# Layer norm in three groups with statistics ahead, and edge rows loaded behind the gathers, in a graph and expert kernel

## The chip, the cores and the metric

One core of a Trainium2 chip runs the whole program. The metric is the device time of one launch in microseconds. Lower is better.

## What is computed

```python
def _layernorm(x, axis=-1, eps=1e-05):
    m = jnp.mean(x, axis=axis, keepdims=True)
    v = jnp.var(x, axis=axis, keepdims=True)
    return (x - m) / jnp.sqrt(v + eps)

# graph layer, on xl = _layernorm(x): 1250 nodes, 20000 edges sorted by dst, 512 columns
msg = jax.nn.relu(xl[src] + edge_attr)
agg = jax.ops.segment_sum(msg, dst, num_segments=1250)
h = xl + agg
h = jax.nn.relu(h @ W1 + b1) @ W2 + b2
h = xl + h
h = (h - h.mean(axis=0)) * jax.lax.rsqrt(h.var(axis=0) + 1e-5) * gamma + beta
x = x + h
# then a mixture of 8 experts, top 2, hidden width 1024, on _layernorm(x), added to x
```

All data are float32. The change touches what leads up to `msg` and the loads beside it.

## The kernel before

The 1250 nodes lie in ten tiles of 128 rows (NT = 10, the last with 98). The 20000 edges are cut into 40 steps of 512 edges (the last has 32); a step has J = 4 rows of edges on each partition, which is 1 MB of edge rows and, as four gathers of 128 rows each, 1 MB of gathered node rows. The program has four stages: the lead (load x, first layer norm, store the normed rows to the scratch tensor `xn_rows` in HBM), the edge stage, the two layers with the batch norm and the routing, and the experts. Every engine has its own hand-written list of instructions, and semaphores order them. Nothing plans the order: what stands in the source is what each engine does.

**The lead.** SyncE (SP) issues the loads of x, one a group of `GROUPS` (L264, L267). It then waits for the edge ids (L268) and issues the first slots of the ring of edge rows. VectorE (DVE) works through the groups in the loop at L671: `moments` (statistics, L656), `variances` (L661, L663), a wait for ScalarE's square root, `shifts` (L666, L667), and then the scaling of all tiles of the group but the first (L680). ScalarE (ACT) does the square root (L448), scales the group's first tile (L450) and issues the store of the group to `xn_rows` (L454, L456). `normed` is the wait for the scaled tiles of a group. TensorE (PE) waits on it before it transposes the tiles, and DVE before it copies them into the aggregate (L707). ACT copies the transposed tiles (L463) once all stores have landed (L458).

**The edge stage.** GpSimd (POOL) waits until all stores have landed (L369) and issues the gathers (L364): step after step, four each, into XRING = 5 slots. SP loads the edge rows into RING = 8 slots (`load_edges`, L271). The steps are taken at places 0 to 39, and place p uses slot p mod 8. The first AHEAD = 2 slots are loaded in the lead. Slot 2 waits for the stores, slot 3 for the gathers of place 0, and slots 4 to 7 wait for nothing more. From place 8 on a load waits on `s_step`, until PE has finished the place eight before. At each place ACT copies the gathered rows to PSUM (L472), DVE adds them to the edge rows (L724), ACT takes the relu (L478), DVE builds a one-hot matrix for the destination tile (L748), and PE multiplies it with the messages (L1140), 4 products in 8 rows of the trace for each tile of nodes that the step's edges reach. ACT copies place p+1 ahead of the relu of place p, so PE cannot start place p before the gathers of place p+1 have landed. L1144 is a tiny product that marks the end of a place on PE (`s_step`). Of the 40 places, 30 reach one tile, nine (5, 6, 7, 12, 18, 19, 23, 29, 30) reach two, and place 39 is the short one with a single product. That makes 48 full segments of 4 products and the short one.

Of the kernel before, what the change touches and what calls it, by code (L numbers as in the profile page):

```python
# [9 lines left out]
ALU = mybir.AluOpType  # L10
ACT = mybir.ActivationFunctionType
# [8 lines left out]
def gnn_moe_program(nc, x, src, dst, edge_attr, W1, b1, W2, b2, gamma, beta,  # L20
# [10 lines left out]
    NT = -(-N // P)  # L31
# [3 lines left out]
    J = 4  # L35
# [22 lines left out]
             for m in range(KD - 1)]  # L58
    TURNED = (3, 4, 7, 2)
    NOWHERE = 2048  # L60
    GROUPS = [(0, 3), (3, 6), (6, 9), (9, NT)]
    HALF = NT // 2
    GUC, DC = 4, 2
    PARTW = GUC + DC
# [15 lines left out]
    with ExitStack() as ctx:  # L80
# [151 lines left out]
        def xrows(ap, a, b):  # L232
            return ap[a * P:b * P, :].rearrange("(c p) d -> p c d", p=P)
# [19 lines left out]

        def normed(engine, g, b):

            engine.wait_ge(s_xna, g + 1)
            engine.wait_ge(s_xnv, b - (g + 1))


        @block.sync  # L260
        def _(sp):
            for g, (a, b) in enumerate(GROUPS):
                if b < NT:
                    sp.dma_start(x_sb[:, a:b, :], xrows(x, a, b)).then_inc(s_xin[g], 16)  # L264
                else:
                    sp.wait_ge(s_padx, 1)
                    sp.dma_start(x_sb[0:LASTN, NT - 1, :], x[(NT - 1) * P:N, :]).then_inc(s_xin[g], 16)  # L267
            sp.wait_ge(s_ids, 64)  # L268

            def load_edges(g, r):  # L270
                sp.dma_start(ea[:, r, :, :],  # L271
                             edge_attr[bass.ds(g * STEP, STEP), :].rearrange("(p j) d -> p j d", j=J)
                             ).then_inc(s_ea[r], 16)

            AHEAD = 2
            for r in range(RING):
                if r == AHEAD:
                    sp.wait_ge(s_xnd, 16 * len(GROUPS))
                elif r == AHEAD + 1:
                    sp.wait_ge(s_xg[0], 16 * J)  # L280
                load_edges(step(0, r), r)
            with sp.Fori(1, ROUNDS - 1) as i:
                for r in range(RING):
                    sp.wait_ge(s_step, i * RING - RING + (r + 1))
                    load_edges(step(i, r), r)
            for r in range(RING):
                g = step(ROUNDS - 1, r)
                sp.wait_ge(s_step, NSTEP - 2 * RING + (r + 1))
                if g < NFULL:
                    load_edges(g, r)  # L290
                else:
                    sp.dma_start(ea[0:TAILP, r, 0, :], edge_attr[g * STEP:E, :]).then_inc(s_ea[r], 16)


            for i, w in enumerate((W1, W2)):
                sp.wait_ge(s_step, NSTEP - RING + (i + 1))
                sp.dma_start(raw[:, i, :].rearrange("p (k d) -> p k d", k=KD), w.rearrange("(k p) d -> p k d", p=P)
                             ).then_inc(s_w12[i], 16)


            def load_gu(e, q):
                for half, w in enumerate((w_gate, w_up)):
                    sp.dma_start(raw[:, q % SRING, :].rearrange("p (k t c) -> p k t c", k=KD, t=2)[:, :, half, :],
                                 w[e, :, q * MPP * P:(q + 1) * MPP * P].rearrange("(k p) c -> p k c", p=P)
                                 ).then_inc(s_raw[q % SRING], 16)

            def load_dn(e, c):
                r = (GUC + c) % SRING
                kk = KH // DC
                for half in (0, 1):  # L310
                    k0 = c * kk + half * kk // 2
                    sp.dma_start(raw[:, r, half * H:(half + 1) * H].rearrange("p (k d) -> p k d", d=D),
                                 w_down[e, k0 * P:(k0 + kk // 2) * P, :].rearrange("(k p) d -> p k d", p=P)
                                 ).then_inc(s_raw[r], 16)

            sp.wait_ge(s_w12l, 2)
            load_gu(0, 1)
            sp.wait_ge(s_ul, NC * KD)
            load_gu(0, 2)
            sp.wait_ge(s_l1, NC * KD)  # L320
            load_gu(0, 0)
            sp.wait_ge(s_x1, NT)
            sp.dma_start(xrows(out, 0, NT - 1), x_sb[:, 0:NT - 1, :]).then_inc(s_sum0, 16)
            sp.dma_start(out[(NT - 1) * P:N, :], x_sb[0:LASTN, NT - 1, :]).then_inc(s_sum0, 16)

            def rest(e):

                sp.wait_ge(s_wl, e * PARTW + 1)
                load_gu(e, 3)
                for c in range(DC):  # L330
                    sp.wait_ge(s_wl, e * PARTW + (c + 2))
                    load_dn(e, c)

            rest(0)
            with sp.Fori(1, NX) as e:
                for q in range(SRING):
                    sp.wait_ge(s_wl, e * PARTW - SRING + (q + 1))
                    load_gu(e, q)
                rest(e)

            sp.wait_ge(s_all, 1)
# [3 lines left out]
        def _(pool):  # L345
# [20 lines left out]
                                            ).then_inc(s_xg[r], 16)  # L366

            pool.wait_ge(s_idx, 1)
            pool.wait_ge(s_xnd, 16 * len(GROUPS))  # L369
            for i in range(ROUNDS):  # L370
                for r in range(RING):
                    g = step(i, r)
# [61 lines left out]
        def _(act):  # L434
# [8 lines left out]
            for t, v in enumerate((b1, b2, gamma, beta)):  # L443
                act.dma_start(vecs[t * KD:(t + 1) * KD, :], v.rearrange("(k p) -> k p", p=P)).then_inc(s_vec, 16)
            act.dma_start(rw[:, :], router_w[:, :]).then_inc(s_vec, 16)
            for g, (a, b) in enumerate(GROUPS):
                act.wait_ge(s_var, g + 1)
                act.activation(rstd[:, a:b], mv[:, a:b, 1], ACT.Sqrt).then_inc(s_std, 1)  # L448
                act.wait_ge(s_shift, g + 1)
                act.activation(xn[:, a, :], x_sb[:, a, :], ACT.Identity, bias=shift[:, a:a + 1],  # L450
                               scale=rstd[:, a:a + 1]).then_inc(s_xna, 1)
                normed(act, g, b)
                if b < NT:
                    act.dma_start(xrows(xn_dram, a, b), xn[:, a:b, :]).then_inc(s_xnd, 16)  # L454
                else:
                    act.dma_start(xn_dram[(NT - 1) * P:N, :], xn[0:LASTN, NT - 1, :]).then_inc(s_xnd, 16)  # L456

            act.wait_ge(s_xnd, 16 * len(GROUPS))  # L458
            for g, (a, b) in enumerate(GROUPS):
                act.wait_ge(s_agg0, g + 1)  # L460
                for c in range(a, b):
# [166 lines left out]
        def _(dve):  # L628
# [26 lines left out]
            def moments(c):  # L655
                fresh(dve.bn_stats(stats[:, c, :], x_sb[:, c, :]))  # L656
# [11 lines left out]
                                                in1=rstd[:, a:b], op0=ALU.mult, op1=ALU.mult)  # L668


            for g, (a, b) in enumerate(GROUPS):  # L671
                dve.wait_ge(s_xin[g], 16)
                for c in range(a, b):
                    moments(c)
                variances(a, b).then_inc(s_var, 1)
                dve.wait_ge(s_std, g + 1)
                shifts(a, b).then_inc(s_shift, 1)
                dve.wait_ge(s_shift, g + 1)
                for c in range(a + 1, b):
                    dve.tensor_scalar(xn[:, c, :], x_sb[:, c, :], rstd[:, c:c + 1], shift[:, c:c + 1],  # L680
                                      ALU.mult, ALU.add).then_inc(s_xnv, 1)


            dve.wait_ge(s_ids, 64)
# [678 lines left out]
```

## Time and profile before

| | us |
|---|---|
| runs shown (three) | 769.5, 771.39, 772.76 |
| their median | 771.39 |
| the profiled execution | 774.73 |
| its span | 772.7 |
| TensorE busy in the span | 693.5 |
| DMA rate over the span | 209 GB/s mean |

The span runs from the first to the last instruction; 2.0 us of the execution's time lie around it. The profiled execution took 3.3 us more than the median. The lead ends at about 25 us and the edge stage at about 248 us. In the edge stage the shares of all engines and of the DMA are high, so the chain of waits tells more than a share does.

### The profile page before, as it was taken

How to read it: one execution, taken by the hardware profiler on the slowest of the kernel's cores; microseconds unless marked ns; L12 is line 12 of the kernel's file. 1: busy time of each engine (PE TensorE's matmuls, PEld its weight loads, DVE VectorE, ACT ScalarE, POOL GpSimd, SP SyncE). 2: the span in 40 equal slices, each digit the busy share in tenths (PEclk: the TensorE clock that was granted, in tenths of full speed). 3: DMA queues.
4: the chain of work that ended last, by engine and by line, in shares of the span. 5: the costliest groups of instructions: out<-in, count | busy, mean ns of one | idle time of the engine just before them, and what ended most of it. 6: DMA issues, size and time to landing. Idle time of an engine off the chain costs nothing.

```text
span 772.7 us, 11798 instructions
## 1 busy us (share of the span) xinstructions
PE 693.5 (90%) x3291; PEld 530.0 (69%) x3292; DVE 468.3 (61%) x801; ACT 358.7 (46%) x406; POOL 251.3 (33%) x242
## 2 busy tenths in 40 slices
PE   0548999799999999994999999999999999999994
PEld 0413333233434788692897998989989899898993
DVE  7538799588797445848775654636546365453420
ACT  2539497477697423541353443425434254342310
POOL 1577777767740000001302404115041150411201
PEclk9859999899999899965999999999999999999997
DMA  8899999999991013082655735637356373562100
GB/s 292 305 409 400 399 402 405 401 362 406 406 385 57 1 56 110 1 284 66 232 181 191 244 119 186 196 123 243 109 183 201 131 248 109 167 209 81 43 0 35
DMA packets 72594, 161.83 MB, mean 209 GB/s; under 512 B 6361, under 2 KB 39145, under 8 KB 67576
## 3 DMA queue, kind: packets, MB, share of 16 engines
q1 hardware_dynamic: 51808, 98.52, 36.0%
q0 software_dynamic: 17888, 57.63, 20.5%
q10 hardware_dynamic: 2872, 5.37, 2.0%
q8 instruction: 12, 0.20, 0.1%
q14 instruction: 14, 0.11, 0.0%
HBM read 148.63 MB, written 13.51 MB: 210 GB/s over the span
## 4 chain that ended last, share of the span: by engine, by line
PE 66%; POOL 9%; DVE 8%; issue 6%; DMA 5%; DVEq 2%; ACT 2%; ACTq 0%; POOLq 0%
PE ps L1092 18%; PE ps L1096 17%; PE ps L1094 17%; POOL xg L364 9%; PE ps L1140 8%; DMA xg<-xn_rows,srcT 3%; PE ps L1086 3%; PE ps L1235 2%; DVEq L743 1%; DVE stats L656 1%; DVE onehot L748 1%; DVE gu_l L879 1%; ACT ps L472 1%; DMA x_sb<-in_x_dram 1%; DVE dn_l L879 1%
## 5 line engine op out<-in xcount | busy, mean ns | idle before, releaser
L1140 PE MATMUL ps<-ea,onehot 128*128 128x512 f32 (+1 forms) x386 | 183.2, 623 | 29.0 <-DVE onehot L748 21.5
L364 POOL DMA_INDIRECT xg<-xn_rows,srcT x157 | 150.1, 956 | 71.5 <-issue 45.4
L1092 PE MATMUL ps<-rT_h,gu_h 128*128 128x352 f32 x512 | 165.2, 323 | 0.5 <-DVE rT_l L964 0.5
L1096 PE MATMUL ps<-rT_h,gu_l 128*128 128x352 f32 x512 | 165.4, 323 | 0.0
L1094 PE MATMUL ps<-rT_l,gu_h 128*128 128x352 f32 x512 | 164.7, 322 | 0.0
L1140 PEld LDWEIGHTS ps<-ea,onehot 128*128 128x128 f32 (+1 forms) x386 | 72.9, 197 | 108.8 <-issue 97.7
L408 POOL DMA_INDIRECT out_dram<-y_sb,target x24 | 25.7, 1073 | 285.5 <-DVE y_sb L981 282.6
L724 DVE TENSOR_TENSOR ea<-ea,ps 128x1024 f32<-128x1024 f32 (+1 forms) x79 | 92.2, 1208 | 24.7 <-ACT ps L472 24.7
L472 ACT COPY ps<-xg 128x1024 f32 (+2 forms) x79 | 78.2, 1007 | 56.6 <-DMA xg<-xn_rows,srcT 31.8
L1092 PEld LDWEIGHTS ps<-rT_h,gu_h 128*128 128x128 f32 x512 | 96.1, 188 | 1.5 <-DVE rT_l L964 1.0
L1096 PEld LDWEIGHTS ps<-rT_h,gu_l 128*128 128x128 f32 x512 | 97.0, 189 | 0.0
L1094 PEld LDWEIGHTS ps<-rT_l,gu_h 128*128 128x128 f32 x512 | 96.2, 188 | 0.3
L879 DVE TENSOR_TENSOR gu_l<-raw,gu_h 128x2048 fp32r<-128x2048 f32 x32 | 73.7, 2303 | 35.3 <-ACT gu_h L522 31.3
L577 ACT CAST hT_h<-act_m 128x352 fp32r<-128x352 f32 x64 | 31.1, 487 | 118.0 <-DVE act_m L970 118.0
L392 POOL DMA_INDIRECT rows<-x_rows,slot_i x24 | 37.2, 1549 | 146.2 <-DVE slot_i L955 137.9
L1092 PE MATMUL ps<-dn_h,hT_h 128*128 128x512 f32 (+1 forms) x192 | 76.8, 400 | 0.0
L478 ACT ACTIVATE ea<-ea 128x2048 f32<-128x2048 f32 (+1 forms) x40 | 75.0, 1874 | 2.2 <-DVE ea L724 2.0
L1096 PE MATMUL ps<-dn_h,hT_l 128*128 128x512 f32 (+1 forms) x192 | 75.8, 395 | 0.0
L1094 PE MATMUL ps<-dn_l,hT_h 128*128 128x512 f32 (+1 forms) x192 | 75.4, 393 | 0.0
L522 ACT CAST gu_h<-raw 128x2048 fp32r<-128x2048 f32 x32 | 60.9, 1908 | 16.7 <-DMA raw<-in_L_ffn_w_up_dram 9.4
L522 ACT CAST dn_h<-raw 128x2048 fp32r<-128x2048 f32 x16 | 29.8, 1907 | 75.3 <-PE ps L1096 75.3
L981 DVE SCALAR_TENSOR_TENSOR y_sb<-ps,w_slot,old 128x512 f32<-128x512 f32 (+1 forms) x24 | 18.0, 749 | 74.0 <-PE ps L1096 74.0
(189 smaller groups left out, 846.3 us busy)
## 6 DMA issues: line engine op xcount, KB each, us to landing
ea<-in_edge_attr_dram SPq DMA_DIRECT2D x39, 1024.0 KB, 8.1
raw<-in_L_ffn_w_gate_dram SPq DMA_DIRECT2D x32, 512.0 KB, 3.7
raw<-in_L_ffn_w_up_dram SPq DMA_DIRECT2D x32, 512.0 KB, 5.4
raw<-in_L_ffn_w_down_dram SPq DMA_DIRECT2D x32, 512.0 KB, 4.2
xg<-xn_rows,srcT POOLq DMA_INDIRECT x157, 9.8
x_sb<-in_x_dram SPq DMA_DIRECT2D x3, 768.0 KB, 6.7
xn_rows<-xn ACTq DMA_DIRECT2D x3, 768.0 KB
out_dram<-x_sb SPq DMA_DIRECT2D x1, 2304.0 KB
```

The lines of the kernel that those rows point to most:

```text
L364: pool.indirect_dma_start(xg[0:parts, slot, j, :], None, xn_dram[:, :], bass.IndirectOffsetOnAxis(ap=srcT[0:parts, g, j:j + 1], axis=0)).t ...
L392: pool.indirect_dma_start(rows[0:w, i, :], None, x2_dram[:, :], column(slot_i, n, i)).then_inc(s_rows[i], 16)
L472: act.copy(ps[:, 4 + h * HJ:4 + h * HJ + n, :], xg[:, slot, h * HJ:h * HJ + n, :].rearrange("p s j d -> p (s j) d")).then_inc(s_xgp, HALVE ...
L478: act.activation(ea[:, r, 0:width, :], ea[:, r, 0:width, :], ACT.Relu).then_inc(s_msg, 1)
L522: act.copy((gu_h + dn_h)[q][:, :], raw[:, q % SRING, :]).then_inc(s_wh, 1)
L577: act.copy(hT2_h[:, m, :], act_m[:, m % 2, :]).then_inc(s_hh, 1)
L724: dve.tensor_tensor(ea[:, r, h * HJ:h * HJ + n, :], ea[:, r, h * HJ:h * HJ + n, :], ps[:, 4 + h * HJ:4 + h * HJ + n, :], ALU.add).then_inc ...
L879: dve.tensor_tensor((gu_l + dn_l)[q][:, :], raw[:, q % SRING, :], (gu_h + dn_h)[q][:, :].bitcast(F32), ALU.subtract).then_inc(s_wl, 1)
L1092: pe.matmul(o, lh, rh, start=first, stop=False, skip_group_check=True)
L1094: pe.matmul(o, lh, rl, start=False, stop=False, skip_group_check=True)
L1096: ins = pe.matmul(o, ll, rh, start=False, stop=last, skip_group_check=True)
L1140: pe.matmul(acc, onehot[0:parts, j, :], ea[0:parts, r, j, :], start=(j == 0), stop=(j == width - 1)).then_inc(s_seg, J // width)
```

## The change

It cuts the ten tiles into groups of 2, 4 and 4 in place of 3, 3, 3 and 1. ACT scales seven of the tiles and DVE tiles 5, 8 and 9; before, ACT scaled tiles 0, 3, 6 and 9 and DVE the other six. DVE takes the statistics of a group ahead of the shifts and scalings of the one before. One slot of edge rows is loaded in the lead; slot 1 waits for the stores, and slot r from 2 on waits for the gathers of place r - 2.

```diff
-    GROUPS = [(0, 3), (3, 6), (6, 9), (9, NT)]
+    GROUPS = [(0, 2), (2, 6), (6, NT)]
+    SCALED_DVE = (5, NT - 2, NT - 1)
+    STORES = len(GROUPS) + 1
...
         def normed(engine, g, b):
 
-            engine.wait_ge(s_xna, g + 1)
-            engine.wait_ge(s_xnv, b - (g + 1))
+            scaled = sum(c < b for c in SCALED_DVE)
+            engine.wait_ge(s_xna, b - scaled)
+            if scaled:
+                engine.wait_ge(s_xnv, scaled)
...
-            AHEAD = 2
+            AHEAD = 1
             for r in range(RING):
                 if r == AHEAD:
-                    sp.wait_ge(s_xnd, 16 * len(GROUPS))
-                elif r == AHEAD + 1:
-                    sp.wait_ge(s_xg[0], 16 * J)
+                    sp.wait_ge(s_xnd, 16 * STORES)
+                elif r > AHEAD:
+                    sp.wait_ge(s_xg[r - AHEAD - 1], 16 * J)
                 load_edges(step(0, r), r)
...
-            for g, (a, b) in enumerate(GROUPS):
+            def roots(g):
+                a, b = GROUPS[g]
                 act.wait_ge(s_var, g + 1)
                 act.activation(rstd[:, a:b], mv[:, a:b, 1], ACT.Sqrt).then_inc(s_std, 1)
+
+            roots(0)
+            for g, (a, b) in enumerate(GROUPS):
                 act.wait_ge(s_shift, g + 1)
-                act.activation(xn[:, a, :], x_sb[:, a, :], ACT.Identity, bias=shift[:, a:a + 1],
-                               scale=rstd[:, a:a + 1]).then_inc(s_xna, 1)
+                for c in range(a, b):
+                    if c not in SCALED_DVE:
+                        act.activation(xn[:, c, :], x_sb[:, c, :], ACT.Identity, bias=shift[:, c:c + 1],
+                                       scale=rstd[:, c:c + 1]).then_inc(s_xna, 1)
+                if g == 1:
+                    roots(2)
                 normed(act, g, b)
                 if b < NT:
                     act.dma_start(xrows(xn_dram, a, b), xn[:, a:b, :]).then_inc(s_xnd, 16)
                 else:
+                    act.dma_start(xrows(xn_dram, a, b - 1), xn[:, a:b - 1, :]).then_inc(s_xnd, 16)
                     act.dma_start(xn_dram[(NT - 1) * P:N, :], xn[0:LASTN, NT - 1, :]).then_inc(s_xnd, 16)
-
-            act.wait_ge(s_xnd, 16 * len(GROUPS))
+                if g == 0:
+                    roots(1)
+
+            act.wait_ge(s_xnd, 16 * STORES)
...
+            def scaled(g, tiles):
+                dve.wait_ge(s_shift, g + 1)
+                for c in tiles:
+                    dve.tensor_scalar(xn[:, c, :], x_sb[:, c, :], rstd[:, c:c + 1], shift[:, c:c + 1],
+                                      ALU.mult, ALU.add).then_inc(s_xnv, 1)
+
+            def shift_of(g):
+                dve.wait_ge(s_std, g + 1)
+                shifts(*GROUPS[g]).then_inc(s_shift, 1)
+
             for g, (a, b) in enumerate(GROUPS):
-                dve.wait_ge(s_xin[g], 16)
+                dve.wait_ge(s_xin[g], 16 if b < NT else 32)
                 for c in range(a, b):
                     moments(c)
+                    if g == 2 and c == a:
+                        shift_of(1)
                 variances(a, b).then_inc(s_var, 1)
-                dve.wait_ge(s_std, g + 1)
-                shifts(a, b).then_inc(s_shift, 1)
-                dve.wait_ge(s_shift, g + 1)
-                for c in range(a + 1, b):
-                    dve.tensor_scalar(xn[:, c, :], x_sb[:, c, :], rstd[:, c:c + 1], shift[:, c:c + 1],
-                                      ALU.mult, ALU.add).then_inc(s_xnv, 1)
+                if g == 0:
+                    shift_of(0)
+            scaled(1, SCALED_DVE[:1])
+            shift_of(2)
+            scaled(2, SCALED_DVE[1:])
```

The last group's load and store are each two DMAs now, one for tiles 6 to 8 and one for the 98 rows of tile 9. POOL's first wait counts STORES in place of the number of groups.

SP, the loads of x and the first ring of edge rows, before (`ea` are edge rows; `s_xnd` counts the stores that have landed, `s_xg0` the gathers of slot 0):

```order
L264 DMA x_sb<-in_x_dram 128x3x512 x3
L267 DMA x_sb<-in_x_dram 98x512 [waits s_padx]
L271 DMA ea<-in_edge_attr_dram 128x2048 [waits s_ids]
L271 DMA ea<-in_edge_attr_dram 128x2048
L271 DMA ea<-in_edge_attr_dram 128x2048 [waits s_xnd]
L271 DMA ea<-in_edge_attr_dram 128x2048 [waits s_xg0]
L271 DMA ea<-in_edge_attr_dram 128x2048 x4
```

The same place on SP in the changed kernel:

```order
L272 DMA x_sb<-in_x_dram 98x512 [waits s_padx]
L276 DMA ea<-in_edge_attr_dram 128x2048 [waits s_ids]
L276 DMA ea<-in_edge_attr_dram 128x2048 [waits s_xnd]
L276 DMA ea<-in_edge_attr_dram 128x2048 [waits s_xg0]
L276 DMA ea<-in_edge_attr_dram 128x2048 [waits s_xg1]
L276 DMA ea<-in_edge_attr_dram 128x2048 [waits s_xg2]
L276 DMA ea<-in_edge_attr_dram 128x2048 [waits s_xg3]
L276 DMA ea<-in_edge_attr_dram 128x2048 [waits s_xg4]
L276 DMA ea<-in_edge_attr_dram 128x2048 [waits s_xg5]
```

One load moved from the lead to behind the stores, and six of the eight now wait for gathers where one did.

ACT, from the store of the second group to the last store, before (`s_var` is DVE's variances, `s_shift` its shifts):

```order
L454 DMA xn_rows<-xn 128x3x512 [waits s_xnv,s_xna]
L448 ACTIVATE rstd<-mv 128x3 [waits s_var]
L450 ACTIVATE xn<-x_sb,shift,rstd 128x512 [waits s_shift]
L454 DMA xn_rows<-xn 128x3x512 [waits s_xnv,s_xna]
L448 ACTIVATE rstd<-mv 128x1 [waits s_var]
L450 ACTIVATE xn<-x_sb,shift,rstd 128x512 [waits s_shift]
L456 DMA xn_rows<-xn 98x512 [waits s_xnv,s_xna]
```

ACT in the changed kernel, from the store of the first group to the last store:

```order
L467 DMA xn_rows<-xn 128x2x512 [waits s_xna]
L454 ACTIVATE rstd<-mv 128x4 [waits s_var]
L461 ACTIVATE xn<-x_sb,shift,rstd 128x512 [waits s_shift]
L461 ACTIVATE xn<-x_sb,shift,rstd 128x512 x2
L454 ACTIVATE rstd<-mv 128x4 [waits s_var]
L467 DMA xn_rows<-xn 128x4x512 [waits s_xnv,s_xna]
L461 ACTIVATE xn<-x_sb,shift,rstd 128x512 [waits s_shift]
L461 ACTIVATE xn<-x_sb,shift,rstd 128x512
L469 DMA xn_rows<-xn 128x3x512 [waits s_xnv,s_xna]
L470 DMA xn_rows<-xn 98x512
```

The stores are of 2, 4, 3 and 1 tiles in place of 3, 3, 3 and 1, and the last two now follow each other directly.

## Rows read from the trace of the kernel before

**Rows 1.** The page, part 1: busy time of TensorE, share and count.

```profile
PE 693.5 (90%) x3291; PEld 530.0 (69%) x3292; DVE 468.3 (61%) x801; ACT 358.7 (46%) x406; POOL 251.3 (33%) x242
```

**Rows 2.** Busy time by stretch: stretch and length; each engine's busy time; PEclk, DMA share, GB/s.

```profile
10.00:24.00 14.00, 3.72 (x23) 3.29 (x23) 12.31 (x40) 3.05 (x6) 0.00 (x0) 1.00 0.99 347
24.00:36.00 12.00, 7.03 (x34) 5.28 (x32) 4.98 (x11) 7.72 (x12) 8.28 (x9) 0.93 0.78 250
36.00:60.00 24.00, 11.36 (x17) 4.64 (x17) 9.39 (x16) 9.50 (x8) 18.21 (x20) 0.61 1.02 409
60.00:140.00 80.00, 73.88 (x177) 30.39 (x176) 67.17 (x132) 58.88 (x47) 60.79 (x64) 1.00 1.02 402
...
160.00:180.00 20.00, 19.47 (x48) 8.02 (x47) 17.83 (x35) 15.17 (x12) 13.56 (x15) 1.00 0.96 366
180.00:220.00 40.00, 38.37 (x93) 15.63 (x92) 35.57 (x72) 31.80 (x26) 30.37 (x32) 1.00 1.02 404
220.00:236.00 16.00, 15.85 (x39) 6.42 (x40) 15.69 (x30) 15.88 (x14) 3.78 (x5) 1.00 0.95 347
```

**Rows 3.** Timeline of the lead: start, length, engine, line, operation.

```profile
5.55 1.88 DVE L656 BATCH_NORM_STATS2 stats<-x_sb 128x6 f32<-128x512 f32 x3 [2.25 <-DMA x_sb<-in_x_dram]
7.46 0.31 DVE L661 BATCH_NORM_AGGREGATE mv<-stats 128x2 f32<-128x6 f32 x3
...
8.02 0.20 ACT L448 ACTIVATE rstd<-mv 128x3 f32<-128x3 f32 x1 [1.79 <-DVE mv L663]
...
8.66 0.81 ACT L450 ACTIVATE xn<-x_sb,shift,rstd 128x512 f32<-128x512 f32 x1 [0.44 <-DVE shift L667]
8.66 1.00 DVE L680 TENSOR_SCALAR xn<-x_sb,rstd,shift 128x512 f32<-128x512 f32 x2
...
10.24 35.82 SPq L271 DMA_DIRECT2D ea<-in_edge_attr_dram  x9
...
20.23 0.34 ACTq L456 DMA_DIRECT2D xn_rows<-xn  x1
```

**Rows 4.** Chain of waits: start, length, what.

```profile
0.82 4.71 DMA x_sb<-in_x_dram
...
20.23 4.16 DMA xn_rows<-xn
...
25.29 1.41 POOL xg L364
...
125.11 14.88 DMA xg<-xn_rows,srcT
```

**Rows 5.** What POOL's gathers waited for: us in total, times, longest.

```profile
POOL xg L364 <- issue: 45.4, 149, 0.3
...
POOL xg L364 <- ACT ps L472: 4.2, 7, 2.4
```

**Rows 6.** ACT's copies of gathered rows, places 0, 2, 3, 19 and 31.

```profile
33.28 1.96 ACT L472 COPY ps<-xg 128x1024 f32<-128x1024 f32 x2
...
50.79 1.96 ACT L472 COPY ps<-xg 128x1024 f32 x2 [6.22 <-DMA xg<-xn_rows,srcT]
...
58.17 1.96 ACT L472 COPY ps<-xg 128x1024 f32 x2 [3.58 <-DMA xg<-xn_rows,srcT]
...
140.23 1.96 ACT L472 COPY ps<-xg 128x1024 f32 x2 [3.88 <-DMA xg<-xn_rows,srcT]
...
202.35 1.96 ACT L472 COPY ps<-xg 128x1024 f32 x2 [2.72 <-DMA xg<-xn_rows,srcT]
```

**Rows 7.** PE's products at place 18 (two segments), place 30 (two) and place 39.

```profile
144.55 9.98 PE L1140 MATMUL ps<-ea,onehot 128*128 128x512 f32 x16 [3.91 <-DVE onehot L748]
...
208.48 7.13 PE L1140 MATMUL ps<-ea,onehot 128*128 128x512 f32 x16 [0.41 <-DVE onehot L748]
...
246.29 1.12 PE L1140 MATMUL ps<-ea,onehot 32*128 32x512 f32 x2
```

**Rows 8.** Gathers issued from 90 to 100 us, time from issue to landing.

```profile
DMA to landing us min/median/max: 5.6/6.6/8.9
```

More of the change, by code:

```diff
@@ L265, in _ @@
                 else:
+                    sp.dma_start(x_sb[:, a:b - 1, :], xrows(x, a, b - 1)).then_inc(s_xin[g], 16)
                     sp.wait_ge(s_padx, 1)
@@ L368, in _ @@
             pool.wait_ge(s_idx, 1)
-            pool.wait_ge(s_xnd, 16 * len(GROUPS))
+            pool.wait_ge(s_xnd, 16 * STORES)
             for i in range(ROUNDS):
```

## The prediction

> **What bounds the kernel now.** Page part 1 comes first. TensorE is busy for 90% of the span [rows 1], so I look for the stage in which something else holds it. The change touches the lead and the start of the edge stage, so I read the busy time by stretch up to 236 us next. The DMA share is 0.99 in the lead from 10 to 24 us and 1.02 from 36 to 140 us, at 402 to 409 GB/s. It drops to 0.78 and 250 GB/s only in the 12 us around the first gathers [rows 2]. So nearly all the time from the lead to 236 us the DMA engines are full. An edge step moves 1 MB of edge rows and 1 MB of gathered rows, 2.10 million bytes, which at 402 GB/s is 5.2 us.
>
> Two other resources run close to that. POOL issues a gather every 1.25 us (0.95 and the 0.3 of issue), 5.0 us a step, and waited for a free slot 4.2 us in total [rows 5]. TensorE needs 3.8 us a segment: from place 19 at 155.04 (the end of place 18's 9.98 us, and 0.5 of gap) to place 39 at 246.29 it worked off 24 segments in 91.3 us [rows 7]. The 48 segments thus make 182 us, 4.7 us a step.
>
> The chain of waits shows who ends last. It goes through x's load, the last store (20.23, 4.16 us) and POOL's gathers from 25.29 on to one gather issued at 125.11 that took 14.88 us [rows 4]. With it the gathers of place 19 were complete and ACT copied them at 140.23 [rows 6]. PE started place 18 at 144.55, 4.3 us later, and ran on to place 39 without a wait of note [rows 7]. So the edge stage ends at 140.23 + 4.3 + 26 segments x 3.8 + 2.85 + 1.1 = 247.3 us. The 2.85 us is place 18's own excess (9.98 us where place 30 took 7.13 for the same 16 rows) behind a wait of 3.9 us. A second limit stands close behind: ACT copied place 31 at 202.35 after a wait for gathers [rows 6]; 202.35 + 4.3 + 10 segments x 3.8 + 1.1 = 245.8.
>
> When are the gathers of place 19 there? In the DMA's terms, when it has moved 20 MB of them and the edge rows issued by then, some 25 slots, since PE's progress frees a slot eight places ahead. Two slots were moved in the lead. So 43 MB at 402 GB/s are 112 us; with 25.3 us of start and 2.7 us of lull this gives 140.2, as the row has it. **The DMA's bytes set place 19, and place 19 sets the end.**
>
> **The change part by part.**
>
> *Layer norm, DVE.* All statistics, aggregates, shifts and scales stay; square roots and shifts are 3 in place of 4, and DVE scales 3 tiles at 0.5 us in place of 6 [rows 3]. The first group has two tiles, so its data are there at about 4.9 us, not 5.5. From the durations in the rows: variances of group 0 ready at 6.5, its scaling on ACT (2 x 0.81) to 8.9, store. Group 1 adds 0.8 million bytes to the first three tiles (5.5 us), which at 347 GB/s [rows 2] land at about 8.0, statistics 4 x 0.63 to 10.5, variances 11.1, one tile's statistics and shifts to 12.25, ACT's three scales to 14.7. Group 2's variances are ready at 14.8, tile 5 at 15.4, and the store of group 1 is issued there. ACT scales tiles 6 and 7 to 17.45 (two more of 0.81 us behind that issue), then come the two last stores, the last at 17.9. Before it was at 20.23 [rows 3]: 2.3 us earlier on the engines.
>
> *The stores' landing.* The last 2.03 million bytes are issued from 15.4 us on. The DMA has done one edge slot and group 0 by about 15, so it idles for some 1.5 us and starts on them at about 17. The lead's rate of 347 GB/s [rows 2] gives 5.9 us, and with some 0.5 us to confirm, 23.4 against 24.39 now. Bounds: at 402 GB/s 22.5; at 285 GB/s, what is left for the 2.5 million bytes of stores in the lead's 14 us if its two slots ran at 402, 24.7. I take 23.4, by the rate of the same mixture of work: 1.0 us gained, with 1.9 gained and 0.3 lost as the ends. The Trainium skill (DMA: Bandwidth & Descriptors, its fit of the time of one DMA) gives 2.0 us plus the bytes at 436 GB/s, which would land them at about 22.1 and make the gain 2.3 us; x's first 786 KB took 4.71 us [rows 4] where that fit has 3.8, so the row is slower than the rule.
>
> *The edge slot taken out of the lead.* It isn't saved, it is moved 1.05 million bytes later: 2.6 us at 402 GB/s. Slot 1 is issued at 23.4, lands by about 29 us, and is needed at about 42: nothing on the path. On the DMA the lead is thus 1.0 us shorter and leaves 2.6 us more: **+1.6 us**.
>
> *Later slots behind gathers.* SP's queue is in order. Slot 7 waits for place 5's gathers, at about 58 us, and behind it wait the loads of places 8 and on. Place 8 goes out at about 59, where the ninth issue ended at 46 [rows 3], and its edge rows are needed some 20 us after: cost 0. The lull at the first gathers (12 us at 250 GB/s [rows 2], 4.5 us lost) stays, since then only POOL's 210 GB/s and one slot run. Slot 2 alone now follows place 0, so I add 0.5 us (0 to 1.5).
>
> *What the gathers gain.* Before, 5 slots issued from 33 us made the gathers of places 2 and 3 come at 50.8 and 58.2, 7.4 us apart [rows 6]. Now they can keep to POOL's 5.0 us: place 3 lands at about 48. PE starts the first places some 8 us earlier. Then the slots freed meanwhile go out in a burst at 58 us, four at once, the gathers beside them fall back towards 7.4 us a step, and some 3.5 us of PE's lead are left at place 8. That is cover and no gain. Ahead of place 16 PE had work in hand, and it now reaches place 17 or 18 earlier and waits there longer, for the same bytes.
>
> *PE, ACT and POOL.* PE's transposes and DVE's copies of the normed tiles wait for groups of 2, 4, 4; they start behind the ids' chain, which moves forward with DVE. ACT's copies still start at the last landing and end with the landing of place 0's gathers: 0.
>
> **Sum**: -1.0 + 2.6 + 0.5 = +2.1 us at place 19 and at place 31, and the rest of the program follows. Against the profiled execution, 774.73 + 2.1 = 776.8. That execution was 3.3 us above the median of the runs shown; from the median, 771.39 + 2.1 = **773.5 us**. This is 0.27%; a measurement of this kernel can tell about 0.5% (3.9 us) from no change.
>
> **The rivals.**
>
> *A: the gathers keep POOL's pace to the end (faster).* If the DMA can move a step in 5.0 us, 419 GB/s, place 19 lands at 24.3 + 100 + 6.6 [rows 8] = 130.9 us, and the end is 130.9 + 4.3 + 98.8 + 1.1 = 235, now without the slow place 18. The same comes from the last gather: 24.3 + 196 + 6.6, a copy, a relu and 4.9 us of products, 235. That is 12 us less, 759 from the median. For it: gathers landed in 6.6 us at 90 to 100 us [rows 8], and the edge queue no longer runs ahead early. Against it: 80 us at a share of 1.02 gave 402 GB/s, and the edge-heavy stretch from 36 to 60 us 409 [rows 2]. The Trainium skill (the same page, Bandwidth) puts the ports' ceiling at 435 GB/s, which would allow this, and the HBM side at about 358, which would not; the trace runs above the second. 0.13.
>
> *B: half of it.* The bytes are as above, but PE's even supply spares the slow place 18 (2.85 us) and the lull from 160 to 180 us (366 GB/s, 1.8 us): +2.1 - 4.7 = -2.6, at most -5 with the better landing. 768.8. For it: both losses follow from waits of unlike length. Against: place 31 holds the end at 245.8 + 2.1 - 1.8. 0.17.
>
> *C: PE runs ahead and feeds the edge queue (slower).* PE being earlier frees slots earlier. One more slot moved before place 19 puts its gathers 2.6 us later: +4.7, and a second slow place like place 18 +2.85, +7.6 in all. It decides once PE reaches place 16 before its gathers. For it: 14.88 us of landing already when PE ran 3.8 us a place. Against: a waiting PE frees no slots, which limits it. 776 to 779. 0.2.
>
> *D: the lead isn't shortened.* The last store lands at 24.4 or later because the DMA idled at 15 to 17 us; then +3.1, 774.5. 0.12.
>
> **How the numbers follow.** Forecast 0.38, A 0.13, B 0.17, C 0.2, D 0.12. Of these faster by over 0.5% are A and half of B: 0.21. Slower are most of C and the tail of D: 0.2. The rest is within 0.5%: 0.59. The range goes from half of A's gain (764) to the worse end of C (779).
>
> **What would show it.** Last store landed at 22.5 to 24.5 and POOL starting at 23.5 to 25.3; ACT's copies of places 2 and 3 at 43 and 48 us; a DMA share over 1 at 400 to 410 GB/s from 36 us on; waits of PE at places 16 to 18; ACT copying place 19 at 141 to 143; the edge stage ending at 248 to 250. I am wrong if the DMA rate from 60 to 140 us is above 415 GB/s, if place 19 is copied before 137, or if the end of the edge stage moves by over 4 us.

## The result and the profile after

The changed kernel took 775.44 us (median of 15 runs) against 772.76 us of the kernel before (15 runs beside it). The ratio is 1.0034, with a 95% interval of 1.0018 to 1.0050: 2.7 us slower between the medians, clear of noise and inside what was called no change. The profiled execution took 776.65 us with a span of 774.6 (774.73 and 772.7 before), and its last product of the edge stage starts at 248.14 us, 1.85 us later than in [rows 7]. So practically all of the difference arises in the lead and the edge stage.

Busy time by stretch of the changed kernel, with the columns of [rows 2]:

```profile
10.00:24.00 14.00, 4.65 (x27) 4.00 (x28) 12.71 (x41) 5.23 (x9) 0.54 (x1) 1.00 0.80 274
24.00:36.00 12.00, 6.29 (x30) 4.85 (x29) 3.39 (x9) 7.93 (x11) 9.12 (x10) 0.86 0.86 304
36.00:60.00 24.00, 17.60 (x24) 7.01 (x25) 13.56 (x21) 13.89 (x12) 18.05 (x19) 0.64 0.96 354
60.00:140.00 80.00, 69.72 (x162) 28.26 (x161) 59.87 (x115) 51.34 (x42) 59.96 (x63) 0.98 1.02 405
...
160.00:180.00 20.00, 19.46 (x48) 7.97 (x47) 17.25 (x35) 15.17 (x12) 13.30 (x14) 1.00 1.02 406
180.00:220.00 40.00, 38.47 (x93) 15.93 (x92) 35.58 (x69) 30.39 (x24) 30.24 (x33) 1.00 1.02 403
```

The last column is what to read. Against [rows 2] the DMA moved less from 10 to 24 us (274 GB/s for 347: (347 - 274) x 14 / 402 = 2.5 us of its full rate), more from 24 to 36 us (304 for 250: 1.6 us won back), less from 36 to 60 us (354 for 409: 3.3 us) and about the same from 60 to 140 us (405 for 402: 0.6 us won). With 0.3 us won in the first 10 us (265 GB/s for 254), the DMA is 3.3 us behind at 140 us. From 160 to 180 us it gains 2.0 us (406 for 366).

The chain of waits of the changed kernel in the lead:

```profile
17.79 4.77 DMA xn_rows<-xn
23.46 1.14 POOL xg L369
```

The last store is issued at 17.79 and lands at 22.56 us, and POOL starts 1.8 us earlier than in [rows 4]. The stretches above are fixed in time, so this shift is in them. Taken from the landing of the last store on, the next 12 us look alike, first in the kernel before, then in the changed one:

```profile
24.39:36.39 12.00, 6.78 (x32) 5.28 (x32) 4.98 (x11) 7.72 (x12) 8.67 (x9) 0.91 0.81 266
22.56:34.56 12.00, 6.97 (x32) 5.56 (x32) 3.74 (x8) 7.72 (x12) 8.66 (x9) 0.92 0.82 270
```

With 270 GB/s for 266 the lull is as deep as it was and only starts sooner. The 1.6 us won from 24 to 36 us are the earlier landing itself, not a second gain beside it.

ACT's copies of gathered rows in the changed kernel, places 0, 2, 3, 17, 18, 19 and 31:

```profile
31.18 1.96 ACT L488 COPY ps<-xg 128x1024 f32<-128x1024 f32 x2 [0.27 <-DMA xg<-xn_rows,srcT]
...
42.82 1.96 ACT L488 COPY ps<-xg 128x1024 f32 x2 [2.21 <-DMA xg<-xn_rows,srcT]
51.61 1.96 ACT L488 COPY ps<-xg 128x1024 f32 x2 [4.99 <-DMA xg<-xn_rows,srcT]
...
130.19 1.96 ACT L488 COPY ps<-xg 128x1024 f32 x2 [1.05 <-DVE ea L751]
137.90 1.96 ACT L488 COPY ps<-xg 128x1024 f32 x2 [3.91 <-DMA xg<-xn_rows,srcT]
144.67 1.96 ACT L488 COPY ps<-xg 128x1024 f32 x2 [2.96 <-DMA xg<-xn_rows,srcT]
...
204.56 1.96 ACT L488 COPY ps<-xg 128x1024 f32 x2 [3.41 <-DMA xg<-xn_rows,srcT]
```

Places 2 and 3 come 8.0 and 6.6 us earlier than in [rows 6]. At place 19 all of it is gone: 144.67 for 140.23, 4.4 us later, and place 31 is 2.2 us later. What PE makes of it, at places 9, 17, 18 and 39:

```profile
100.95 5.37 PE L1167 MATMUL ps<-ea,onehot 128*128 128x512 f32 x8 [3.78 <-DVE onehot L775]
...
142.21 5.22 PE L1167 MATMUL ps<-ea,onehot 128*128 128x512 f32 x8 [3.94 <-DVE onehot L775]
148.97 7.13 PE L1167 MATMUL ps<-ea,onehot 128*128 128x512 f32 x16 [1.44 <-DVE onehot L775]
...
248.14 1.11 PE L1167 MATMUL ps<-ea,onehot 32*128 32x512 f32 x2
```

PE starts place 18 at 148.97, 4.3 us behind ACT's copy as before. But the long wait of 3.94 us now stands ahead of place 17, which ran slowly (5.22 us where 3.70 is usual), and place 18 ran at full speed, 7.13 us for 9.98 in [rows 7]. So the end moved by 4.4 - 2.85 = 1.6 us, and 1.85 was measured.

The gathers issued from 90 to 100 us took longer to land than in [rows 8]:

```profile
DMA to landing us min/median/max: 14.1/15.7/17.6
```

POOL runs far ahead of the DMA already there, just when PE comes to wait at place 9. The burst of edge rows for the slots freed meanwhile and the bytes missed while the slots were staged would both have this effect; no run separates them.

### The profile page after: what moved, and what is told of

Its sections match the earlier page's. It is cut to its first block, busy times and chain, and to the rows that moved or that the text cites. A ratio compares the mean times of both kernels' runs of the same rounds, so it can differ in the third digit from the quotient of the medians.

```text
span 774.6 us, 11785 instructions
## 1 busy us (share of the span) xinstructions
PE 697.6 (90%) x3291; PEld 531.5 (69%) x3292; DVE 466.6 (60%) x794; ACT 360.5 (47%) x408; POOL 252.2 (33%) x242
## 3 DMA queue, kind: packets, MB, share of 16 engines
q10 hardware_dynamic: 2872, 5.37, 1.9%
## 4 chain that ended last, share of the span: by engine, by line
PE 67%; DMA 10%; DVE 7%; POOL 6%; issue 5%; DVEq 2%; ACT 2%; ACTq 0%; POOLq 0%
PE ps L1119 18%; PE ps L1123 17%; PE ps L1121 17%; PE ps L1167 9%; DMA xg<-xn_rows,srcT 8%; POOL xg L369 5%; PE ps L1113 3%; PE ps L1262 2%; DMA x_sb<-in_x_dram 1%; DVEq L770 1%; DVE onehot L775 1%; DVE gu_l L906 1%; DVE stats L672 1%; DMA xn_rows<-xn 1%; DVE dn_l L906 1%
## 5 line engine op out<-in xcount | busy, mean ns | idle before, releaser
L1167 PE MATMUL ps<-ea,onehot 128*128 128x512 f32 (+1 forms) x386 | 187.0, 633 | 29.1 <-DVE onehot L775 21.7
L593 ACT CAST hT_h<-act_m 128x352 fp32r<-128x352 f32 x64 | 31.1, 487 | 117.9 <-DVE act_m L997 117.9
```

What stands on the lines that cost most here:

```text
L593: act.copy(hT2_h[:, m, :], act_m[:, m % 2, :]).then_inc(s_hh, 1)
L1167: pe.matmul(acc, onehot[0:parts, j, :], ea[0:parts, r, j, :], start=(j == 0), stop=(j == width - 1)).then_inc(s_seg, J // width)
```

## The experiments

The ratios are to the kernel before, which ran beside each on the same chip.

**ln_only: the layer norm's part alone.** The changed kernel with the ring of before.

```diff
-            AHEAD = 1
+            AHEAD = 2
...
-                elif r > AHEAD:
-                    sp.wait_ge(s_xg[r - AHEAD - 1], 16 * J)
+                elif r == AHEAD + 1:
+                    sp.wait_ge(s_xg[0], 16 * J)
```

> The new layer norm with the old ring (two slots in the lead, slots 4 to 7 free after place 0). Theory (the DMA's bytes set place 19): the second slot fills the hole that the changed kernel's DMA has at 14 to 17 us, the last store lands at about 23.5 us (24.4 before, 22.6 in the changed kernel) and no bytes are moved behind it, so the whole is 1 us faster than the kernel before (ratio 0.9985 to 1.000). Rival (the layer norm's regrouping itself costs, by later copies on ACT or DVE): ratio 1.002 or more.

Measured: ratio 0.9987 (0.9963 to 1.0011), in the expected range, though the interval holds 1. But the profiled execution, at 775.98 us the slowest of its 12, doesn't show the gain: POOL's first gather is at 25.27 us, as before (25.29), and place 19 is copied at 141.11, 0.9 us later than before. The last store, and the busy time by stretch in lead and lull:

```profile
17.59 6.78 DMA xn_rows<-xn
...
10.00:24.00 14.00, 3.97 (x23) 3.29 (x23) 13.07 (x42) 4.15 (x7) 0.00 (x0) 1.00 0.94 341
24.00:36.00 12.00, 6.13 (x32) 4.74 (x32) 2.00 (x2) 7.71 (x12) 8.29 (x9) 0.97 0.78 234
```

With two slots in the lead the DMA moves 341 GB/s again (347 before), and the stores land no earlier (24.37 us, for 24.39) although ACT issues the last one 2.6 us earlier. The 23.5 us that I had expected was wrong. The 1.8 us of the changed kernel's earlier start are thus the slot that was taken out of the DMA's way, not the regrouped layer norm. The interval ends below the 1.002 of the rival, which is ruled out.

**ring_only: the ring's part alone.** The kernel before with `AHEAD = 1` and the staged waits of the change.

> The old layer norm with the new ring. Theory: the lead's DMA is full, so the stores land some 1 to 1.5 us earlier, 2.6 us of bytes move behind them, and the paced slots leave the DMA short from 36 to 60 us (354 GB/s in the changed kernel, 409 before: 3.3 us). Ratio 1.003 to 1.006, place 19 copied at 143 to 146 us. Rival (gathers first is a gain that the layer norm hides): ratio 1.000 or below.

Measured: ratio 1.0047 (1.0019 to 1.0076). POOL starts at 23.29 us, place 19 is copied at 145.27, the last product starts at 250.16. Its last store, and its stretch of staged slots:

```profile
20.12 2.27 DMA xn_rows<-xn
...
36.00:60.00 24.00, 16.54 (x26) 6.57 (x26) 14.32 (x25) 15.17 (x12) 18.21 (x20) 0.69 0.96 359
```

All numbers lie where the theory had them, except that the stores landed 2.0 us earlier for the 1 to 1.5 expected. The ring's part alone has the whole loss. It also confirms who moves the landing: the old layer norm issues its last store at 20.12 us (20.23 before), and with one slot less in the lead it still lands at 22.39. Over all profiled executions here, the eight with one slot in the lead have POOL's first gather at 23.1 to 24.1 us, and the six with two slots at 24.7 to 25.9.

**one_free: one slot in the lead, the later ones not staged.** Only the staged waits are undone.

```diff
-                elif r > AHEAD:
-                    sp.wait_ge(s_xg[r - AHEAD - 1], 16 * J)
+                elif r == AHEAD + 1:
+                    sp.wait_ge(s_xg[0], 16 * J)
```

> The changed kernel, but slots 3 to 7 wait for nothing beyond place 0's gathers. Theory: the DMA is back at 400 GB/s or more from 36 to 60 us, worth some 2 to 3 us: ratio to the kernel before 0.999 to 1.001, place 19 copied at about 142. Rival (the slots' pacing costs nothing, since PE has work in hand later): the same time as the changed kernel, ratio 1.003.

Measured: ratio 1.0010 (0.9982 to 1.0038).

```profile
36.00:60.00 24.00, 11.41 (x18) 4.56 (x18) 8.16 (x12) 8.70 (x9) 18.07 (x20) 0.69 1.02 410
```

The rate is back at 410 GB/s, and place 19 is copied at 141.05, 3.6 us earlier than in the changed kernel: the staging's 3.3 us. In the seven profiled executions with staged slots the rate from 36 to 60 us is 354 to 365 GB/s; before, here, in ln_only, and in ln_behind1 and ln_behind2_w below it is 403 to 410. So the two parts of the ring's change come apart at place 19: the slot moved out of the lead, with the earlier landing that it brings, makes it 0.8 us later than before (140.23), and the staging adds the 3.6. As ln_only has the bytes of before and yet 141.11, one execution can be off by about 1 us. Its PE started place 1 at 53.75 us where the changed kernel's did at 47.16, so it lost the early start and was none the worse for it. In the profiled execution the last product still starts at 248.49, because ACT copied place 30 only at 196.66 us, after 3.11 us of waiting for gathers, and PE then ran place 29 slowly behind its own wait of 2.28 us (8.82 us for two segments where 7.13 is usual). The intervals of this kernel and of the changed one overlap, so it is the trace's rate and place 19 that carry this verdict, with the ratio pointing the same way. At the end of the edge stage no run shows the staging's cost by itself.

**behind2: edge rows that run less far ahead.** The changed kernel, with two added to every wait on `s_step`.

```diff
-                    sp.wait_ge(s_step, i * RING - RING + (r + 1))
+                    sp.wait_ge(s_step, i * RING - RING + (r + 3))
...
-                sp.wait_ge(s_step, NSTEP - 2 * RING + (r + 1))
+                sp.wait_ge(s_step, NSTEP - 2 * RING + (r + 3))
```

> The changed kernel, but from place 8 on each slot's load waits for two more places of PE (place p for the end of place p - 6). Theory: place 19's gathers have two slots (5.2 us of DMA) fewer ahead of them and are copied at about 140 us in place of 144.7; the limits of places 18 and 30 fall by as much, and what holds the end is then the last gathers' own landing: 3 to 6 us faster than the changed kernel, ratio to before 0.996 to 1.000. Rival (the landing of a gather does not depend on how far the edge rows run ahead, or PE's own 3.8 us a segment binds): no change against the changed kernel, ratio 1.003.

Measured: ratio 0.9998 (0.9974 to 1.0022), against 1.0034 (1.0018 to 1.0050) of the changed kernel. ACT's copies of places 19 and 36 to 38:

```profile
138.85 1.96 ACT L488 COPY ps<-xg 128x1024 f32 x2 [3.83 <-DMA xg<-xn_rows,srcT]
...
225.88 1.96 ACT L488 COPY ps<-xg 128x1024 f32<-128x1024 f32 x2 [0.95 <-DMA xg<-xn_rows,srcT]
231.68 1.96 ACT L488 COPY ps<-xg 128x1024 f32<-128x1024 f32 x2 [1.99 <-DMA xg<-xn_rows,srcT]
236.21 1.96 ACT L488 COPY ps<-xg 128x1024 f32<-128x1024 f32 x2 [0.73 <-DMA xg<-xn_rows,srcT]
```

Place 19 comes 5.8 us earlier than in the changed kernel, for 5.2 worked out from two slots of bytes: how far the edge rows run ahead does set that place. But ACT now waits for the last gathers, up to 236 us, where the changed kernel had them in time. The bytes were moved to the end, and the last product starts at 247.79 for 248.14. Two things give back nearly all of the 5.8 us in the trace. PE waited 2.00 and 0.75 us ahead of places 36 and 37, which is the "last gathers' own landing" of the expectation. The rest is place 18, which took 10.18 us behind a wait of 3.82, where the changed kernel had 7.13.

**half_edges: half the edge rows' bytes from place 8 on.**

```diff
-            def load_edges(g, r):
-                sp.dma_start(ea[:, r, :, :],
+            def load_edges(g, r, rows=J):
+                sp.dma_start(ea[:, r, 0:rows, :],
...
-                    load_edges(step(i, r), r)
+                    load_edges(step(i, r), r, HJ)
```

> The changed kernel, but from place 8 on only the first two of a step's four edge rows a partition are loaded, 0.5 MB in place of 1 MB (the others keep what the slot held, so this part of the messages is wrong and the routing may change: only the edge stage's end is read). Theory (the DMA's bytes hold the edge stage): the DMA share falls under 0.9 from 60 to 220 us, ACT copies place 19 at 128 to 133 us, and the last product starts at 230 to 236 us (248.1 in the changed kernel), where POOL's 5.0 us a step and PE's 3.8 us a segment hold it. Rival (PE's or ACT's chain binds): the last product at 245 us or later.

This leaves out half of each message's edge data from place 8 on, so the routing behind it differs and only the edge stage is read.

Measured: the last product starts at 237.52 us, 10.6 us sooner, and place 19 is copied at 130.23. Stretches of this kernel, from 60 to 160 us:

```profile
60.00:140.00 80.00, 74.94 (x178) 31.03 (x179) 67.17 (x135) 61.06 (x49) 60.70 (x64) 1.00 0.96 348
140.00:160.00 20.00, 19.05 (x46) 7.78 (x45) 17.80 (x35) 14.51 (x12) 15.23 (x16) 1.00 0.89 301
```

Fewer bytes and nothing else bring place 19 forward by 14.4 us, so the DMA does hold place 19. The gathers keep POOL's pace there, as in rival A of the prediction, which had place 19 at 130.9; but ACT's last wait ahead of it is 0.22 us for DVE, and no longer for gathers. The end is 1.5 us later than the window I gave. The share fell less than I said, to 0.96 at 348 GB/s up to 140 us, so a share near 1 doesn't tell how many bytes the DMA moves. In the last places POOL's own pace holds. It issues the gathers 1.27 us apart from 23.14 to 220.56 us and waits for ACT for only 1.8 us of it, and ACT then waits 2.68 and 1.77 us for the gathers of places 37 and 38.

**narrow_products, short_relu, narrow_short: taking work from PE, from ACT, and from both.** In the first the third and fourth product of a segment take 64 of 512 columns; in the second the relu covers one edge row of four. This leaves out part of the aggregate or of the relu, and the routing behind it differs, so only the edge stage's end is read.

```diff
+                        cols = D if j < HJ else D // 8
-                        pe.matmul(acc, onehot[0:parts, j, :], ea[0:parts, r, j, :], start=(j == 0),
+                        pe.matmul(acc[:, 0:cols], onehot[0:parts, j, :], ea[0:parts, r, j, 0:cols], start=(j == 0),
```

```diff
-                act.activation(ea[:, r, 0:width, :], ea[:, r, 0:width, :], ACT.Relu).then_inc(s_msg, 1)
+                act.activation(ea[:, r, 0:1, :], ea[:, r, 0:1, :], ACT.Relu).then_inc(s_msg, 1)
```

> The changed kernel, but the third and fourth product of a segment take 64 of 512 columns (this leaves out part of the aggregate; only the edge stage's end is read). A segment takes PE some 2.2 us in place of 3.8. Theory (bytes): PE waits for gathers at nearly every place, the DMA stays at 400 GB/s, and the last product starts at 237 to 243 us, 5 to 11 us sooner, since no more than the landing of the last gathers and a short tail is left. Rival (PE binds from place 18 on): some 35 to 45 us sooner, 205 to 213 us.

> The changed kernel with ACT's relu of one edge row a partition in place of four (this leaves out most of the relu; only the edge stage's end is read). ACT's 3.9 us a place (copy 1.96, relu 1.91) falls to some 2.5. If ACT's cadence was no limit as long as PE needs 3.8 us a segment, the last product stays at 247 to 249 us. If ACT held the end, it comes at 245 or earlier.

> The narrow products with the short relu (both leave out part of the messages; only the edge stage's end is read). Theory: the narrow products alone gained nothing because ACT's copy and relu, 3.7 to 3.8 us a place, took over from PE behind place 32. Without it the last product starts at 236 to 243 us, short behind the landing of the last gathers. Rival (something else than ACT, such as DVE's add, one-hots and sum of 3.7 us, or the gathers, holds the places behind 32): 246 us or later.

Measured, the start of the last product: 249.55, 249.67 and 247.26 us, for 248.14 in the changed kernel. Neither theory had its number for the narrow products: with 2.4 us of PE a segment in place of 3.7, the stage ended no sooner. The short relu was to stay within 247 to 249 us and came 0.7 us later; that ACT alone holds the end, 245 or earlier, is out. ACT isn't what took over from PE either, since narrow_short is at 247.26 where I had 236 to 243. In narrow_products the gathers still held place 30, copied at 201.71 us after a wait of 4.15 (197.21 without one in the changed kernel). That a faster PE freed slots sooner, and so put more edge rows ahead of these gathers, would explain it, but no run separates this. Busy time from 212 to 240 us shows who holds the places behind it:

```profile
212.00:240.00 28.00, 18.61 (x70) 10.35 (x69) 27.06 (x55) 25.29 (x22) 12.32 (x13) 1.00 0.90 340
```

One place of narrow_short on DVE and PE, from its timeline, and the next place's add:

```profile
226.72 2.35 DVE L751 TENSOR_TENSOR ea<-ea,ps 128x1024 f32<-128x1024 f32 x2
...
228.98 0.90 DVE L775 TENSOR_TENSOR onehot<-node,dstT 128x128 f32<-128x128 f32 x4
229.48 2.37 PE L1168 MATMUL ps<-ea,onehot 128*128 128x512 f32 x8 [1.21 <-DVE onehot L775]
229.79 0.69 DVE L766 TENSOR_TENSOR agg<-agg,ps  x1
...
230.38 2.35 DVE L751 TENSOR_TENSOR ea<-ea,ps 128x1024 f32<-128x1024 f32 x2
```

DVE is busy for 27.06 of 28 us. Its add (2.35), one-hots and sum (0.69) make a place every 3.66 us (226.72 to 230.38), with ACT's relu shortened as well. PE waits 1.21 us for one-hots at each place. So in places of one segment DVE's 3.7 us stands right behind PE's 3.8 us, and ACT's copy and relu (1.96 + 1.91, partly overlapping the next) beside them. Three engines have nearly the same cadence, and taking work from PE, from ACT or from both moved the end to between 0.9 us sooner and 1.5 us later. That DVE holds these places is read from the traces; no run took work from DVE.

**Versions that fill the DMA and let the edge rows run less far ahead.** All have the new layer norm and two slots in the lead. ln_behind1 adds one to the waits on `s_step`. ln_behind2_w adds two, and puts the loads of W1 and W2 two places later. lull issues slot 3 with slot 2, at the stores' landing; lull_behind1 does this and adds one. Against ln_only:

```diff
# ln_behind1 and lull_behind1 (here and in the wait of the last round); ln_behind2_w adds 3 in place of 2
-                    sp.wait_ge(s_step, i * RING - RING + (r + 1))
+                    sp.wait_ge(s_step, i * RING - RING + (r + 2))
# ln_behind2_w
-                sp.wait_ge(s_step, NSTEP - RING + (i + 1))
+                sp.wait_ge(s_step, NSTEP - RING + (i + 3))
# lull and lull_behind1
-                elif r == AHEAD + 1:
+                elif r == AHEAD + 2:
                     sp.wait_ge(s_xg[0], 16 * J)
```

> The new layer norm with the old ring, and from place 8 on each slot's load waits for one more place of PE. Theory: the gathers of places 19 and 31 have one slot (2.6 us) fewer ahead of them, while the landing of the last gathers does not yet hold the end: 1 to 2.5 us faster than the new layer norm with the old ring, ratio to before 0.996 to 0.998. Rival (the sum of the bytes already holds the last gathers too): ratio 0.9985 to 1.000, as without it.

> The new layer norm with the old ring, each slot's load from place 8 on behind two more places of PE, and the loads of W1 and W2 two places later, after the last gathers. Theory: two slots fewer ahead of places 19 and 31, and the last gathers no longer share the DMA with 2 MB of weights: 3 to 5 us faster than before, ratio 0.9935 to 0.996. Rival (the last gathers and edge rows, moved towards the end, hold it): ratio 0.998 to 1.000.

> The new layer norm with two slots in the lead, and slots 2 and 3 both issued at the landing of the stores, slots 4 to 7 behind place 0's gathers. Theory (bytes): the stretch from 24 to 36 us, where the DMA moves 234 to 304 GB/s, takes 1 MB more, so places 19 and 31 come up to 2.6 us earlier: 1 to 2 us faster than the same kernel with one slot there, ratio to before 0.996 to 0.998. Rival (the first gathers are pushed back by as much): ratio 0.9985 to 1.000.

> The same, with each slot's load from place 8 on behind one more place of PE. Theory: both add up, ratio to before 0.994 to 0.997. Rival (the last gathers hold the end): ratio 0.9975 to 0.999.

| | ratio to before | 95% interval | place 19 copied | last product |
|---|---|---|---|---|
| ln_behind1 | 0.9979 | 0.9955 to 1.0002 | 139.69 | 245.49 |
| ln_behind2_w | 1.0006 | 0.9986 to 1.0027 | 140.10 | 245.38 |
| lull | 0.9976 | 0.9953 to 0.9999 | 139.95 | 246.18 |
| lull_behind1 | 0.9978 | 0.9957 to 0.9998 | 140.61 | 247.31 |

lull and ln_behind1 are each where the theory had them, but both intervals also hold what their rivals had, so the runs don't decide. lull filled the lull, from 24 to 36 us:

```profile
24.00:36.00 12.00, 6.83 (x32) 5.38 (x32) 0.30 (x1) 7.22 (x12) 8.32 (x9) 0.91 0.88 324
```

324 GB/s for 234 in ln_only is worth 2.7 us, of which 1.1 us is given back from 36 to 60 us (388 GB/s for 406); place 19 comes 1.2 us sooner than in ln_only. Nothing shows that the two add up: lull_behind1 lies inside the interval of either, at its rival's ratio, and copies place 19 no earlier. ln_behind2_w did not gain at all in its runs, for which its rival had 0.998 to 1.000; its trace is of the second fastest of 12 executions (769.94 us, median 772.93), and what made the others slower stays open. lull and lull_behind1 are faster than both kernels of this case, by about 0.2% over the kernel before, at the edge of what was measured.

## Why the prediction came out right, and which steps missed

**The bytes set place 19, and place 19 the end.** Shown as far as it goes: half the edge bytes moved place 19 by 14.4 us, two slots fewer ahead moved it by 5.8 us for 5.2 worked out, and in the changed kernel the prediction's own sum without place 18's 2.85 us gives 144.67 + 4.3 + 98.8 + 1.1 = 248.9 for the end of the last product, which ends at 249.25. The byte count that gave 140.2 is looser than it looks: it took 2.7 us for a lull that the prediction later puts at 4.5, and its count of slots is "some 25". The claim was too narrow in one point. The prediction's "TensorE needs 3.8 us a segment" was taken for PE's limit alone; DVE makes 3.7 us a place as well.

**The earlier landing, -1.0 us.** Measured: -1.8 us (24.39 to 22.56, POOL 25.29 to 23.46), just inside its bounds of 1.9. The engines' side was 2.4 us earlier, for 2.3 worked out (last issue at 17.79, for 17.9). The stores moved at 381 GB/s from 18 to 20 us, where I had taken the lead's 347, since behind the last issue the DMA had only stores to move. The Trainium skill's fit for one DMA on the GpSimd path (DMA: Bandwidth & Descriptors, Anatomy of one DMA), by which the prediction's estimate had the stores land at about 22.1, came nearer to the 22.56 of this trace than my 23.4. ln_only and ring_only then showed that the gain is the missing slot's and not the layer norm's, which the prediction had credited to both without telling them apart.

**The slot taken out, +2.6 us.** The DMA moved 2.5 us less from 10 to 24 us. Of the right size: in one_free this and the 1.8 us of earlier landing left place 19 0.8 us later than before.

**The lull and the later slots, +0.5 us.** This is the term that was mis-sized. The lull stayed, as the prediction said (270 GB/s for 266 in the 12 us behind the landing). The staging itself cost 3.3 us of DMA time from 36 to 60 us, at 354 GB/s where the prediction wanted a share over 1 at 400 to 410. I had taken one slot beside POOL's gathers for enough to fill the DMA. It isn't, since each slot waits for the landing of gathers. SP issued slots 1 to 7 at 22.6, 31.1, 38.6, 42.6, 51.4, 54.0 and 61.5 us, so 2.6 to 8.8 us apart, the last for the 58 foreseen; place 3 was copied at 51.6, for the 48 foreseen. Where the prediction has +0.5 us, the term measures +3.3 us on the DMA, and +3.6 at place 19 between one_free and the changed kernel.

**Place 19 and the end.** 142.3 was worked out and 144.67 measured. Of the 4.4 us later than before the stretches explain 3.3. The rest is mostly bytes: up to the copy of place 19 the DMA had moved 53.0 MB (366 GB/s over 144.67 us) where it was 52.6 MB before (375 over 140.23), some 0.9 us at 402 GB/s. That PE was ahead and had freed slots sooner (rival C) would bring this, but no run separates it. The forecast kept place 18's slow 2.85 us; they vanished, since the long wait went to place 17. That is a part of rival B, and so is the lull from 160 to 180 us, which filled (406 GB/s). The two misses, 2.3 us at place 19 one way and 2.85 at place 18 the other, nearly cancelled. That is luck: +2.1 was predicted at the end, +1.85 traced, +2.7 timed, with place 19 at twice the delay that was forecast.

**Early gathers are cover and no gain.** Right: PE started place 1 at 47.16 us, 8 us earlier than before, and then waited 3.78 us ahead of place 9 and 3.94 ahead of place 17. **The rivals.** A fell by the change's rate of 405 GB/s from 60 to 140 us, with gathers landing in 14 to 18 us; half_edges, 10.6 us sooner at the end, shows its price was about right if the DMA had the room. D didn't occur.

## What to carry to other kernels

Where the DMA is full, its time is an account of bytes: a load that is moved behind a wait is paid for later at the full rate, and only a stretch in which the DMA moves less than it could is worth filling or costs anything. Starting the first steps earlier gains nothing when a later step is held by the sum of all bytes before it; look for the last wait for data, and count what was moved ahead of it. Before work is taken from an engine that looks like the bound, put the cadences of all engines for one step side by side, as here PE's 3.8, DVE's 3.7 and ACT's 3.9 us.

## What the hardware showed that I had not expected

Gathers and edge rows both queued don't share the DMA evenly. In the kernel before, five slots issued at once made gathers land one step per 7.4 us [rows 6], while POOL issued one per 5.0 us. From 90 to 140 us the loads of edge rows kept landing in about 8 us (7.7 to 8.3 before, 8.0 to 8.2 in the changed kernel), whether the gathers took 6 us or 19. The backlog falls on the gathers' queue.

Products often ran slowly behind a long wait of PE: 5.37 us for 3.70 at place 9 of the changed kernel behind 3.78 us and 5.22 at place 17 behind 3.94, 9.98 for 7.13 at place 18 before, and 8.82 for 7.13 behind 2.28 us in one_free and behind 1.88 us in ring_only. Behind the wait of 1.44 us they didn't, nor behind 2.62 us at place 17 of ln_behind2_w, so the wait's length alone doesn't tell. Place 18 of the kernel before, by stretch:

```profile
144.00:148.00 4.00, 3.45 (x4) 1.51 (x5) 1.93 (x6) 2.92 (x4) 3.05 (x4) 0.50 1.02 408
148.00:152.00 4.00, 4.00 (x8) 1.77 (x7) 1.19 (x4) 0.92 (x1) 3.09 (x4) 0.71 1.03 387
152.00:156.00 4.00, 3.59 (x10) 1.33 (x9) 4.00 (x8) 2.26 (x3) 3.08 (x4) 1.00 1.03 386
```

The granted clock is at 0.50, the lower of the two levels (1.2 GHz), as the products begin, and back at 1.00 (2.4 GHz) from 152 us on. Where the long wait falls decides whether this costs anything: ahead of a place that the next gathers hold anyway it is free, ahead of the last such place it costs 2.85 us.
